# Transposing gathered features two pairs at a time, between sums and units

## The chip, the cores and the metric

The kernel runs on one core of one Trainium2 chip. A core has TensorE for matmuls and transposes (PE in the profile, with its weight loads shown apart as PEld), VectorE (DVE), ScalarE (ACT), GpSimd (POOL), which here issues the indirect gathers, and SyncE (SP). The metric is device time in microseconds (us) of one execution; lower is better. A profiled execution also has a span, from its first to its last instruction.

## The reference, cut to what matters

1024 rows each look up 32 features of 64 numbers. For each of the 496 pairs of different features a 64x64 matrix joins the two, and the results pass through a small network of three layers.

```python
e = jnp.stack([tbl_0[ids[:, 0]], ..., tbl_31[ids[:, 31]]], axis=1)      # (1024, 32, 64)
II, JJ = np.triu_indices(32, k=1)
z = jnp.sum(e, axis=-1)
outer = jnp.einsum('bpd,pde,bpe->bp', e[:, II, :], kernels, e[:, JJ, :])
h = jnp.concatenate([z, outer, dense_ctx], axis=1)
h = jnp.maximum(h @ W_top1 + b_top1, 0.0)
h = jnp.maximum(h @ W_top2 + b_top2, 0.0)
y = h @ W_top3
```

## The kernel before

The 1024 rows are taken in 4 blocks of 256. In each block the 32 features are 16 pairs (feature 2m and 2m+1), so there are 64 pairs in all, numbered 0 to 63 in the order in which they are used. Five kinds of work matter.

- **Gathers.** GpSimd issues 4 indirect gathers for each pair into `x_nat`, which has 8 slots (`X_SLOTS`); a slot is refilled when the pair before in it has been transposed (`s_xt`).
- **A pair.** TensorE transposes the pair's two tiles of 128x128 into the PSUM bank `xt_ps` (line 378), and ScalarE copies them to `x2` (line 301). `x2` holds two blocks.
- **A unit.** Two products T of a feature pair with a matrix of weights, 8 matmul instructions (lines 398 and 400, always in twos that run together on the two halves of the array). The result goes into one of three buffers `t_ps` (`T_SLOTS`), and VectorE multiplies it by `x2` into `prod` (line 352). Unit s waits until VectorE is done with unit s-3. There are 256 units, 64 for each block.
- **A sum round.** 8 matmul instructions (line 416) that add `prod` of two units over the partitions into `z_ps`. There are 128 rounds, and they come in batches of 4, 3, 3, 3, 3 (`SUM_BATCHES`), so a batch of 3 rounds follows each 6 units and a batch of 4 follows 8 units.
- **Embedding sums.** After the last pair of a block, 32 matmuls (line 425) into `xt_ps` that wait for ScalarE's copy of that pair, and a copy by ScalarE (line 313).

A list, `plan`, is made ahead of time by adding up assumed costs. It sets one order of pairs, units, sums and embedding sums, and TensorE and ScalarE both follow it. A pair is put into it as soon as the assumed clock says that its gathers have landed, wherever that falls: between two units or between a sum batch and the next unit:

```python
if pairs < PAIRS and now >= FIRST + EVERY * (pairs + 1) and units >= (pairs // NF - 1) * S:
    plan.append(("pair", pairs))
```

In the text a **cycle** is one run of units with its sum batch, from the first instruction after a batch of sums to the first after the next one. A **boundary** is the place from sums to units, where a cycle begins; a **mid-run** place lies between two units.

Of the kernel before, what the change touches and what calls it, by code (L numbers as in the profile page):

```python
# [4 lines left out]
PART = 128  # L5
# [3 lines left out]
NF = F // 2  # L9
# [83 lines left out]
def build(nc, ids, tables, kmat, dense_t, w1, b1, w2, b2, w3, out):  # L93
# [15 lines left out]
    with ExitStack() as ctx:  # L109
# [57 lines left out]
        def pair_m(n):  # L167
            return n // NF, NF - 1 - n % NF
# [4 lines left out]
        def pairs_needed(s):  # L173
            return s // S * NF + NF - min(a for a, _ in SUPERS[s % S])

        FIRST, EVERY, UNIT, PAIR, ROUND = 8.0, 2.55 * CHUNKS, 0.95, 0.2 * CHUNKS, 1.0
        plan = []
        now, units, rounds, pairs, others, batches = 0.0, 0, 0, 0, 0, 0  # L180
        while units < ALL_S:
            if pairs < PAIRS and now >= FIRST + EVERY * (pairs + 1) and units >= (pairs // NF - 1) * S:
                plan.append(("pair", pairs))
                pairs += 1
                now += PAIR
                if pairs % NF == 0:
                    plan.append(("embedding sums", pairs // NF - 1))
                    now += 4 * ROUND / SUB
            elif pairs_needed(units) <= pairs:
                while others < len(ALL_INNER) and ALL_INNER[others] <= units + OTHER_LEAD and \  # L190
                        pairs_needed(ALL_INNER[others]) <= pairs + 1:
                    plan.append(("other", ALL_INNER[others]))
                    others += 1
                plan.append(("unit", units))
                units += 1
                now += UNIT
                if units - SUM_LAG >= A_ROUND * (rounds + SUM_BATCHES[batches % len(SUM_BATCHES)]):
                    for _ in range(SUM_BATCHES[batches % len(SUM_BATCHES)]):
                        plan.append(("sum", rounds))
                        rounds += 1  # L200
                        now += ROUND
                    batches += 1
            else:
                now = max(now, FIRST + EVERY * (pairs + 1))
        plan.append(("layer 1", 0))
        while rounds < ALL_ROUNDS:
            plan.append(("sum", rounds))
            rounds += 1

# [57 lines left out]
        @block.gpsimd  # L269
        def _(pool):  # L270
            pool.wait_ge(s_const, 1)
            nc.gpsimd.affine_select(out=ident[:, :], in_=ident[:, :], compare_op=ALU.not_equal, fill=1.0,
                                    base=0, pattern=[[-1, PART]], channel_multiplier=1).then_inc(s_ident, 1)
            pool.wait_ge(s_ids, 16)
            for n in range(PAIRS):
                b, m = pair_m(n)
                slot = n % X_SLOTS
                if n >= X_SLOTS:

                    pool.wait_ge(s_xt, n - X_SLOTS + 1)  # L280
                for r in range(2):
                    f = 2 * m + r
                    for c in range(CHUNKS):
                        at = (b * CHUNKS + c) * F + f
                        nc.gpsimd.indirect_dma_start(  # L285
                            x_nat[:, slot, c, D * r:D * r + D], None, tables[f],
                            bass.IndirectOffsetOnAxis(ap=ids_all[:, at:at + 1], axis=0),
                        ).then_inc(s_gather[slot], 16)

        @block.scalar  # L290
        def _(act):
            act.dma_start(ids_all[:, :], ids).then_inc(s_ids, 16)
            for what, n in plan:
                if what == "pair":
                    b, m = pair_m(n)
                    if b >= X_BLOCKS:

                        act.wait_ge(s_prod, (b - X_BLOCKS + 1) * S)
                        act.wait_ge(s_xsum, b - X_BLOCKS + 1)
                    act.wait_ge(s_xt, n + 1)  # L300
                    nc.scalar.copy(x2_of(b)[:, m, :], xt_ps[:, 0:W]).then_inc(s_x2, 1)  # L301
                elif what == "other":
                    b, k = n // S, ALL_INNER.index(n)
                    a = SUPERS[n % S][0][0]
                    act.wait_ge(s_x2, pairs_needed(n) - 1)
                    if k >= O_SLOTS:

                        act.wait_ge(s_t, ALL_INNER[k - O_SLOTS] + 1)
                    nc.scalar.copy(x_other[D:PART, k % O_SLOTS, :, :], x2_of(b)[0:D, a + 1:a + 2 * SUB:2, :])\  # L309
                        .then_inc(s_other, 1)  # L310
                elif what == "embedding sums":
                    act.wait_ge(s_xsum, n + 1)
                    nc.scalar.copy(z_sb[:, LAST_Z, block_cols(n)], xt_ps[:, 0:W]).then_inc(s_zout, 1)
                elif what == "sum" and n % ROUNDS_A_Z == ROUNDS_A_Z - 1:
                    b, gen = n // ROUNDS, n % ROUNDS // ROUNDS_A_Z
                    act.wait_ge(s_sum, n + 1)
                    nc.scalar.copy(z_sb[:, gen * SUB:gen * SUB + SUB, block_cols(b)],  # L317
                                   z_ps[:, :].rearrange("p (j b) -> p j b", b=W)).then_inc(s_zout, 1)
            act.wait_ge(s_small, 48)
            for q, (layer, h, n) in enumerate(LAYERS):  # L320
                if not by_act(q):
                    continue
                act.wait_ge(s_layer, q + 1)
                if layer == 3:
                    nc.scalar.copy(y_sb[0:1, cols(h)], bank(q)[0:1, :]).then_inc(s_hact, 1)
                else:
                    bias, dst = (b1_sb, h1_sb) if layer == 1 else (b2_sb, h2_sb)
                    nc.scalar.activation(dst[:, n, cols(h)], bank(q), RELU, bias=bias[:, n:n + 1]).then_inc(s_hact, 1)
# [36 lines left out]

        @block.tensor
        def _(pe):
            def pair(n):
                b, m = pair_m(n)
                slot = n % X_SLOTS  # L370
                pe.wait_ge(s_gather[slot], GATHERED * (n // X_SLOTS + 1))
                if n > 0:

                    pe.wait_ge(s_x2, n)
                    if n % NF == 0:
                        pe.wait_ge(s_zout, z_done(b - 1, None))
                for c in range(CHUNKS):
                    last = nc.tensor.transpose(xt_ps[:, c * PART:c * PART + PART], x_nat[:, slot, c, :], ident[:, :])  # L378
                last.then_inc(s_xt, 1)

            def unit(s):
                b, units = s // S, SUPERS[s % S]
                if b == 0:
                    for c in range(K_CHUNKS):
                        if s * SUB <= c * K_CHUNK < s * SUB + SUB:
                            pe.wait_ge(s_k[c], 16)
                pe.wait_ge(s_x2, pairs_needed(s))
                if s >= T_SLOTS:
                    pe.wait_ge(s_prod, s - T_SLOTS + 1)
                if units[0][1] is None:  # L390

                    n = ALL_INNER.index(s)
                    pe.wait_ge(s_other, n + 1)
                for j, (a, m) in enumerate(units):
                    k = s % S * SUB + j
                    at = slice(k * PART, k * PART + PART)
                    second = x2_of(b)[D:PART, a, :] if m is not None else x_other[D:PART, n % O_SLOTS, j, :]
                    nc.tensor.matmul(t_ps[:, s % T_SLOTS, j * W:j * W + W], k_sb[0:D, at], x2_of(b)[0:D, a, :],  # L398
                                     start=True, stop=True)
                    last = nc.tensor.matmul(t_ps[:, s % T_SLOTS, HB + j * W:HB + j * W + W], k_sb[D:PART, at], second,  # L400
                                            start=True, stop=True)
                last.then_inc(s_t, 1)
# [16 lines left out]
                last.then_inc(s_sum, 1)  # L419

            def embedding_sums(b):
                pe.wait_ge(s_x2, (b + 1) * NF)
                for m in range(NF):
                    k, c = m // 4, m % 4
                    last = nc.tensor.matmul(xt_ps[ROWS * c:ROWS * c + ROWS, 0:W], selector(k), x2_of(b)[:, m, :],  # L425
                                            start=(k == 0), stop=(k == NF // 4 - 1))
                last.then_inc(s_xsum, 1)
# [25 lines left out]
            pe.wait_ge(s_const, 4)  # L453
            pe.wait_ge(s_ident, 1)
            for what, n in plan:
                if what == "pair":
                    pair(n)
                elif what == "unit":
                    unit(n)
                elif what == "sum":  # L460
# [79 lines left out]
```

## Time and profile before

| what | value |
| --- | --- |
| median of 3 runs | 486.73 us (486.45 to 486.78) |
| the profiled execution's own time | 486.58 us |
| its span | 484.8 us |
| busy: PE, DVE, ACT, POOL | 451.1, 300.4, 45.2, 242.8 us |
| granted TensorE clock, mean | 1.000 |

Busy time counts an engine's instructions once where they overlap. TensorE's matmuls are pipelined, so a busy TensorE is not one at its peak; how far apart two of its instructions start tells more than how long a row of it is.

### The profile page before, as it was taken

How to read it: one execution, taken by the hardware profiler on the slowest of the kernel's cores; microseconds unless marked ns; L12 is line 12 of the kernel's file. 1: busy time of each engine (PE TensorE's matmuls, PEld its weight loads, DVE VectorE, ACT ScalarE, POOL GpSimd, SP SyncE). 2: the span in 40 equal slices, each digit the busy share in tenths (PEclk: the TensorE clock that was granted, in tenths of full speed). 3: DMA queues.
4: the chain of work that ended last, by engine and by line, in shares of the span. 5: the costliest groups of instructions: out<-in, count | busy, mean ns of one | idle time of the engine just before them, and what ended most of it. 6: DMA issues, size and time to landing. Idle time of an engine off the chain costs nothing.

```text
span 484.8 us, 8199 instructions
## 1 busy us (share of the span) xinstructions
PE 451.1 (93%) x3448; PEld 260.9 (54%) x3448; DVE 300.4 (62%) x267; ACT 45.2 (9%) x100; POOL 242.8 (50%) x261
## 2 busy tenths in 40 slices
PE   0178999999999999999999999999999999999997
PEld 0045665656665566556646555665566556553442
DVE  0037687576887568786848867786868778821011
ACT  1010101100111001001110010011100000000111
POOL 5777777777777777777777777760000000000000
PEclk9999999999999999999999999999999999999999
DMA  8961111111111111111111111110000000000000
GB/s 319 386 215 28 28 26 28 29 26 28 27 26 28 28 29 29 28 29 25 28 28 26 28 28 25 28 26 4 1 1 0 1 2 1 1 0 0 1 0 0
DMA packets 11461, 19.35 MB, mean 40 GB/s; under 512 B 4865, under 2 KB 4993, under 8 KB 11298
## 3 DMA queue, kind: packets, MB, share of 16 engines
q0 software_dynamic: 8192, 8.40, 7.5%
q1 hardware_dynamic: 3090, 10.30, 5.6%
q8 instruction: 28, 0.46, 0.4%
q10 hardware_dynamic: 144, 0.13, 0.2%
q14 instruction: 7, 0.06, 0.0%
HBM read 18.81 MB, written 0.00 MB: 39 GB/s over the span
## 4 chain that ended last, share of the span: by engine, by line
PE 57%; POOL 30%; issue 10%; DMA 2%; ACT 0%; DVE 0%; ACTq 0%
POOL x_nat L285 30%; PE t_ps L398 27%; PE z_ps L416 14%; PE t_ps L449 5%; PE t_ps L400 2%; PE t_ps L476 2%; PE xt_ps L378 2%; DMA x_nat<-in_tbl,ids_all 1%; PE xt_ps L449 1%; PE z_ps L449 1%; PE xt_ps L425 1%; DMA ids_all<-in_ids 1%; PE t_ps L485 1%; PE xt_ps L476 1%; ACT x L301 0%
## 5 line engine op out<-in xcount | busy, mean ns | idle before, releaser
L352 DVE TENSOR_TENSOR prod<-t_ps,x 128x1024 f32<-128x1024 f32 x240 | 277.0, 1217 | 119.1 <-PE t_ps L400 119.1
L285 POOL DMA_INDIRECT x_nat<-in_tbl,ids_all x256 | 242.3, 947 | 81.0 <-issue 77.1
L398 PE MATMUL t_ps<-x,k_sb 64*128 64x256 f32 x1024 | 252.9, 390 | 3.1 <-ACT x L301 1.9
L400 PE MATMUL t_ps<-x,k_sb 64*128 64x256 f32 x960 | 240.5, 392 | 0.0
L398 PEld LDWEIGHTS t_ps<-x,k_sb 64*128 64x128 f32 x1024 | 181.4, 188 | 58.2 <-issue 38.3
L400 PEld LDWEIGHTS t_ps<-x,k_sb 64*128 64x128 f32 x960 | 169.6, 188 | 0.0
L416 PE MATMUL z_ps<-prod,select 128*32 128x512 f32 x1024 | 118.2, 596 | 0.0
L416 PEld LDWEIGHTS z_ps<-prod,select 128*32 128x32 f32 x1024 | 29.2, 109 | 66.4 <-issue 42.7
L378 PE MATMUL xt_ps<-ident,x_nat 128*128 128x128 f32 x128 | 29.0, 309 | 26.1 <-DMA x_nat<-in_tbl,ids_all 25.5
L301 ACT COPY x<-xt_ps 128x256 f32<-128x256 f32 x64 | 23.9, 373 | 263.3 <-PE xt_ps L378 253.7
L378 PEld LDWEIGHTS xt_ps<-ident,x_nat 128*128 128x128 f32 x128 | 13.2, 144 | 61.1 <-issue 40.8
L348 DVE TENSOR_TENSOR prod<-t_ps,x 128x1024 f32<-128x1024 f32 x16 | 19.5, 1219 | 14.3 <-PE t_ps L400 14.3
L363 DVE TENSOR_SCALAR k_sb<-t_ps,b_sb 128x512 f32<-128x512 f32 x5 | 3.8, 751 | 37.7 <-PE t_ps L449 25.5
L449 PE MATMUL t_ps<-z_sb,w_sb 128*128 128x512 f32 x60 | 26.2, 594 | 0.0
L449 PEld LDWEIGHTS t_ps<-z_sb,w_sb 128*128 128x128 f32 x60 | 11.3, 190 | 14.7 <-issue 14.7
L400 PE MATMUL t_ps<-x_other,k_sb 64*128 64x256 f32 x64 | 17.5, 394 | 0.0
L317 ACT COPY z_sb<-z_ps 128x512 f32<-128x512 f32 x8 | 4.7, 586 | 134.7 <-PE z_ps L416 134.7
L400 PEld LDWEIGHTS t_ps<-x_other,k_sb 64*128 64x128 f32 x64 | 11.5, 191 | 0.0
L476 PE MATMUL t_ps<-k_sb,w_sb 128*128 128x512 f32 x24 | 10.5, 593 | 0.0
L309 ACT COPY x_other<-x 64x512 f32<-64x512 f32 x16 | 9.8, 616 | 0.4
L425 PE MATMUL xt_ps<-x,select 128*32 128x256 f32 x128 | 7.7, 382 | 2.0 <-ACT x L301 2.0
L476 PEld LDWEIGHTS t_ps<-k_sb,w_sb 128*128 128x128 f32 x24 | 4.6, 190 | 5.7 <-issue 5.7
(25 smaller groups left out, 35.8 us busy)
## 6 DMA issues: line engine op xcount, KB each, us to landing
k_sb<-in_kmat SPq DMA_DIRECT2D x16, 512.0 KB, 10.5
x_nat<-in_tbl,ids_all POOLq DMA_INDIRECT x256, 2.4
w_sb<-in_w SPq DMA_DIRECT2D x1, 1280.0 KB, 15.1
w_sb<-in_w SPq DMA_DIRECT2D x1, 512.0 KB, 15.5
ids_all<-in_ids ACTq DMA_DIRECT2D x1, 128.0 KB, 3.8
z_sb<-in_dense_t SPq DMA_DIRECT2D x2, 32.0 KB, 1.7
b_sb<-in_b SPq DMA_DIRECT2D x1, 2.0 KB
b_sb<-in_b SPq DMA_DIRECT2D x1, 1.0 KB
```

The lines of the kernel that those rows point to most:

```text
L285: nc.gpsimd.indirect_dma_start(x_nat[:, slot, c, D * r:D * r + D], None, tables[f], bass.IndirectOffsetOnAxis(ap=ids_all[:, at:at + 1], ax ...
L301: nc.scalar.copy(x2_of(b)[:, m, :], xt_ps[:, 0:W]).then_inc(s_x2, 1)
L309: nc.scalar.copy(x_other[D:PART, k % O_SLOTS, :, :], x2_of(b)[0:D, a + 1:a + 2 * SUB:2, :])\
L348: nc.vector.tensor_tensor(dst, src, xj, ALU.mult).then_inc(s_prod, 1)
L352: last = nc.vector.tensor_tensor(dst[:, :, at:at + n, :], src[:, :, at:at + n, :], xj, ALU.mult)
L378: last = nc.tensor.transpose(xt_ps[:, c * PART:c * PART + PART], x_nat[:, slot, c, :], ident[:, :])
L398: nc.tensor.matmul(t_ps[:, s % T_SLOTS, j * W:j * W + W], k_sb[0:D, at], x2_of(b)[0:D, a, :], start=True, stop=True)
L400: last = nc.tensor.matmul(t_ps[:, s % T_SLOTS, HB + j * W:HB + j * W + W], k_sb[D:PART, at], second, start=True, stop=True)
L416: last = nc.tensor.matmul(z_ps[ROWS * c:ROWS * c + ROWS, :], selector(k), prod[:, s % P_SLOTS, c % 2 * HB:c % 2 * HB + HB], start=(k == 0) ...
L425: last = nc.tensor.matmul(xt_ps[ROWS * c:ROWS * c + ROWS, 0:W], selector(k), x2_of(b)[:, m, :], start=(k == 0), stop=(k == NF // 4 - 1))
L449: last = nc.tensor.matmul(bank(q), w1_sb[:, zt, n * PART:n * PART + PART], z_sb[:, zt, cols(h)], start=(zt == order[0][0]), stop=(zt == or ...
L476: last = nc.tensor.matmul(bank(q), w2_sb[:, k, n * PART:n * PART + PART], h1_sb[:, k, cols(h)], start=(k == 0), stop=(k == N1 - 1))
```

## The change

Pairs are now put into the order in groups of up to two (`SUB` is 2), and only at a boundary, or where the next unit could not run without them. A group writes its pairs side by side into the 512 columns of `xt_ps`, and one copy by ScalarE takes the group to `x2`. The semaphores `s_xt` and `s_x2` count groups and not pairs, and `groups_until(n)` turns a count of pairs into one of groups. Two of the assumed costs change as well. No gather, unit, sum or transpose is added or removed.

```diff
-        FIRST, EVERY, UNIT, PAIR, ROUND = 8.0, 2.55 * CHUNKS, 0.95, 0.2 * CHUNKS, 1.0
+        FIRST, EVERY, UNIT, PAIR, ROUND = 7.0, 2.5 * CHUNKS, 0.95, 0.2 * CHUNKS, 1.0
...
         while units < ALL_S:
-            if pairs < PAIRS and now >= FIRST + EVERY * (pairs + 1) and units >= (pairs // NF - 1) * S:
-                plan.append(("pair", pairs))
-                pairs += 1
-                now += PAIR
+            here = 0
+            while here < SUB and (here == 0 or (pairs + here) % NF) and pairs + here < PAIRS and \
+                    now >= FIRST + EVERY * (pairs + here + 1) and units >= ((pairs + here) // NF - 1) * S:
+                here += 1
+            if here and (between or pairs_needed(units) > pairs):
+                plan.append(("pairs", (pairs, here)))
+                group_of += [group_of[-1] + 1 if group_of else 0] * here
+                pairs += here
+                now += PAIR * here
+                between = False
...
+        def groups_until(n):
+
+            return group_of[n - 1] + 1
...
-                    pool.wait_ge(s_xt, n - X_SLOTS + 1)
+                    pool.wait_ge(s_xt, groups_until(n - X_SLOTS + 1))
...
-                    act.wait_ge(s_xt, n + 1)
-                    nc.scalar.copy(x2_of(b)[:, m, :], xt_ps[:, 0:W]).then_inc(s_x2, 1)
+                    act.wait_ge(s_xt, groups_until(first + here))
+                    nc.scalar.copy(x2_of(b)[:, m:m + here, :], xt_ps[:, 0:here * W].rearrange("p (m b) -> p m b", b=W))\
+                        .then_inc(s_x2, 1)
...
-            def pair(n):
-                b, m = pair_m(n)
-                slot = n % X_SLOTS
-                pe.wait_ge(s_gather[slot], GATHERED * (n // X_SLOTS + 1))
-                if n > 0:
-
-                    pe.wait_ge(s_x2, n)
-                    if n % NF == 0:
-                        pe.wait_ge(s_zout, z_done(b - 1, None))
-                for c in range(CHUNKS):
-                    last = nc.tensor.transpose(xt_ps[:, c * PART:c * PART + PART], x_nat[:, slot, c, :], ident[:, :])
+            def pairs(first, here):
+                if first > 0:
+
+                    pe.wait_ge(s_x2, groups_until(first))
+                    if first % NF == 0:
+                        pe.wait_ge(s_zout, z_done(first // NF - 1, None))
+                for n in range(first, first + here):
+                    slot = n % X_SLOTS
+                    pe.wait_ge(s_gather[slot], GATHERED * (n // X_SLOTS + 1))
+
+                    at = (first + here - 1 - n) * W
+                    for c in range(CHUNKS):
+                        last = nc.tensor.transpose(xt_ps[:, at + c * PART:at + c * PART + PART], x_nat[:, slot, c, :],
+                                                   ident[:, :])
                 last.then_inc(s_xt, 1)
```

The order of TensorE, first place: the cycle that begins after the units 0 to 48. `xt_ps<-ident,x_nat` are transposes, `t_ps<-x,k_sb` unit matmuls (four rows make a unit, each of two instructions on the chip), `z_ps<-prod,select` sums. Before, pair 19 stands at the boundary and pair 20 two units later:

```order
221 L416 MATMUL z_ps<-prod,select 32x512 x12
222 L378 MATMUL xt_ps<-ident,x_nat 128x128 x2
223 L398 MATMUL t_ps<-x,k_sb 128x256
224 L400 MATMUL t_ps<-x,k_sb 128x256
225 L398 MATMUL t_ps<-x,k_sb 128x256
226 L400 MATMUL t_ps<-x,k_sb 128x256
227 L398 MATMUL t_ps<-x,k_sb 128x256
228 L400 MATMUL t_ps<-x,k_sb 128x256
229 L398 MATMUL t_ps<-x,k_sb 128x256
230 L400 MATMUL t_ps<-x,k_sb 128x256
231 L378 MATMUL xt_ps<-ident,x_nat 128x128 x2
232 L398 MATMUL t_ps<-x,k_sb 128x256
```

The same place on TensorE in the changed kernel, with the same units behind the boundary:

```order
216 L436 MATMUL z_ps<-prod,select 32x512 x12
217 L397 MATMUL xt_ps<-ident,x_nat 128x128 x4
218 L418 MATMUL t_ps<-x,k_sb 128x256
219 L420 MATMUL t_ps<-x,k_sb 128x256
220 L418 MATMUL t_ps<-x,k_sb 128x256
221 L420 MATMUL t_ps<-x,k_sb 128x256
```

Two pairs (here 16 and 17) now stand together at the boundary, and the six units that follow are not interrupted. Between pair 7 and unit 195 there are 29 cycles in either kernel, with the same units and sums: 24 of 6 units and 3 sum rounds, 5 of 8 and 4. Before, 26 of them open with a pair and 31 pairs stand mid-run; unit 195 opens the cycle behind them with no pair ahead of it. In the changed kernel 26 boundaries have two pairs, 4 have one (pairs 7, 9, 14 and 15), and one pair (8) is left mid-run, ahead of the unit that needs it; the last group (62 and 63) and the last embedding sums stand right ahead of unit 195. From unit 195 on both orders are the same.

Second place: ScalarE's order from the same stretch on, before (`x<-xt_ps` is the copy of pairs to `x2`):

```order
13 L301 COPY x<-xt_ps 128x256 x7
14 L309 COPY x_other<-x 64x512
15 L301 COPY x<-xt_ps 128x256
16 L309 COPY x_other<-x 64x512
17 L301 COPY x<-xt_ps 128x256
18 L317 COPY z_sb<-z_ps 128x2x256
```

And on ScalarE in the changed kernel:

```order
13 L317 COPY x<-xt_ps 128x512 x2
14 L326 COPY x_other<-x 64x512
15 L317 COPY x<-xt_ps 128x512
16 L326 COPY x_other<-x 64x512
17 L334 COPY z_sb<-z_ps 128x2x256
18 L317 COPY x<-xt_ps 128x512 x2
```

One copy of 512 columns stands where two of 256 stood; the copies for `x_other` and `z_sb` keep their order.

## Rows read from the trace of the kernel before

**Rows 1.** The page: TensorE's busy time, and its granted clock in 40 slices.
```profile
PE 451.1 (93%) x3448; PEld 260.9 (54%) x3448; DVE 300.4 (62%) x267; ACT 45.2 (9%) x100; POOL 242.8 (50%) x261
PEclk9999999999999999999999999999999999999999
```

**Rows 2.** TensorE's timeline behind the last pair: start us, us, what.
```profile
340.51 0.48 PE L398 MATMUL t_ps<-x,k_sb 64*128 64x256 f32 x1
...
352.29 0.48 PE L398 MATMUL t_ps<-x,k_sb 64*128 64x256 f32 x1
...
369.62 0.48 PE L398 MATMUL t_ps<-x,k_sb 64*128 64x256 f32 x1
```

**Rows 3.** TensorE's timeline, the cycle with pairs 19 and 20.
```profile
109.95 0.44 PE L378 MATMUL xt_ps<-ident,x_nat 128*128 128x128 f32 x2
110.31 0.48 PE L398 MATMUL t_ps<-x,k_sb 64*128 64x256 f32 x1
...
111.93 0.38 PE L398 MATMUL t_ps<-x,k_sb 64*128 64x256 f32 x1
...
112.24 0.44 PE L378 MATMUL xt_ps<-ident,x_nat 128*128 128x128 f32 x2
112.61 0.48 PE L398 MATMUL t_ps<-x,k_sb 64*128 64x256 f32 x1
...
116.30 2.78 PE L416 MATMUL z_ps<-prod,select 128*32 128x512 f32 x24
119.01 0.33 PE L378 MATMUL xt_ps<-ident,x_nat 128*128 128x128 f32 x1
```

**Rows 4.** VectorE's timeline: the run of rows 3, then one without a pair.
```profile
111.57 6.91 DVE L352 TENSOR_TENSOR prod<-t_ps,x 128x1024 f32<-128x1024 f32 x6 [2.15 <-PE t_ps L400]
...
362.21 6.88 DVE L352 TENSOR_TENSOR prod<-t_ps,x 128x1024 f32<-128x1024 f32 x6 [1.78 <-PE t_ps L400]
```

**Rows 5.** TensorE's timeline: pair 37 at a boundary, 38 one unit later, 39.
```profile
200.16 0.44 PE L378 MATMUL xt_ps<-ident,x_nat 128*128 128x128 f32 x2
...
201.59 0.44 PE L378 MATMUL xt_ps<-ident,x_nat 128*128 128x128 f32 x2
...
209.49 0.44 PE L378 MATMUL xt_ps<-ident,x_nat 128*128 128x128 f32 x2
```

**Rows 6.** Pair 37 closer: its two weight loads, its second transpose alone, the next unit.
```profile
200.16 0.20 PEld L378 LDWEIGHTS xt_ps<-ident,x_nat 128*128 128x128 f32 x2 [0.84 <-issue]
...
200.33 0.27 PE L378 MATMUL xt_ps<-ident,x_nat 128*128 128x128 f32 x1
...
200.53 0.48 PE L398 MATMUL t_ps<-x,k_sb 64*128 64x256 f32 x1
```

**Rows 7.** TensorE's timeline: pair 31, its block's embedding sums, the next unit.
```profile
167.35 0.44 PE L378 MATMUL xt_ps<-ident,x_nat 128*128 128x128 f32 x2
168.25 1.93 PE L425 MATMUL xt_ps<-x,select 128*32 128x256 f32 x32 [0.46 <-ACT x L301]
170.11 0.48 PE L398 MATMUL t_ps<-x,k_sb 64*128 64x256 f32 x1
```

**Rows 8.** TensorE's timeline at pair 7 and the unit that needs it.
```profile
48.71 0.44 PE L378 MATMUL xt_ps<-ident,x_nat 128*128 128x128 f32 x2
49.61 0.48 PE L398 MATMUL t_ps<-x,k_sb 64*128 64x256 f32 x1 [0.46 <-ACT x L301]
```

**Rows 9.** ScalarE's timeline: a copy of 256 columns, and one of 512.
```profile
110.42 0.37 ACT L301 COPY x<-xt_ps 128x256 f32<-128x256 f32 x1 [6.39 <-PE xt_ps L378]
...
387.08 0.59 ACT L317 COPY z_sb<-z_ps 128x512 f32<-128x512 f32 x1 [44.69 <-PE z_ps L416]
```

**Rows 10.** GpSimd's last gather (timeline), the gathers' landing (page), waits from 48 to 330 us.
```profile
323.94 0.95 POOL L285 DMA_INDIRECT x_nat<-in_tbl,ids_all  x1 [0.30 <-issue]
...
x_nat<-in_tbl,ids_all POOLq DMA_INDIRECT x256, 2.4
...
PEld xt_ps L378 <- DMA x_nat<-in_tbl,ids_all: 8.4, 14, 0.8
```

More of the change, by code:

```diff
@@ L174, in pairs_needed @@
             return s // S * NF + NF - min(a for a, _ in SUPERS[s % S])
-        FIRST, EVERY, UNIT, PAIR, ROUND = 8.0, 2.55 * CHUNKS, 0.95, 0.2 * CHUNKS, 1.0
+        FIRST, EVERY, UNIT, PAIR, ROUND = 7.0, 2.5 * CHUNKS, 0.95, 0.2 * CHUNKS, 1.0
         plan = []
         now, units, rounds, pairs, others, batches = 0.0, 0, 0, 0, 0, 0
+        between = True
+        group_of = []
         while units < ALL_S:
-            if pairs < PAIRS and now >= FIRST + EVERY * (pairs + 1) and units >= (pairs // NF - 1) * S:
-                plan.append(("pair", pairs))
-                pairs += 1
-                now += PAIR
+            here = 0
[8 more added lines that the diff above has]
+                between = False
                 if pairs % NF == 0:
@@ L189, in build @@
             elif pairs_needed(units) <= pairs:
+                between = False
                 while others < len(ALL_INNER) and ALL_INNER[others] <= units + OTHER_LEAD and \
@@ L202, in build @@
                     batches += 1
+                    between = True
             else:
@@ L293, in _ @@
             for what, n in plan:
-                if what == "pair":
-                    b, m = pair_m(n)
+                if what == "pairs":
+                    first, here = n
+                    b, m = pair_m(first + here - 1)
                     if b >= X_BLOCKS:
@@ L304, in _ @@
                     a = SUPERS[n % S][0][0]
-                    act.wait_ge(s_x2, pairs_needed(n) - 1)
+                    act.wait_ge(s_x2, groups_until(pairs_needed(n) - 1))
                     if k >= O_SLOTS:
@@ L367, in _ @@
         def _(pe):
-            def pair(n):
-                b, m = pair_m(n)
-                slot = n % X_SLOTS
-                pe.wait_ge(s_gather[slot], GATHERED * (n // X_SLOTS + 1))
-                if n > 0:
-                    pe.wait_ge(s_x2, n)
-                    if n % NF == 0:
-                        pe.wait_ge(s_zout, z_done(b - 1, None))
-                for c in range(CHUNKS):
-                    last = nc.tensor.transpose(xt_ps[:, c * PART:c * PART + PART], x_nat[:, slot, c, :], ident[:, :])
+            def pairs(first, here):
[10 more added lines that the diff above has]
+                                                   ident[:, :])
                 last.then_inc(s_xt, 1)
@@ L386, in unit @@
                             pe.wait_ge(s_k[c], 16)
-                pe.wait_ge(s_x2, pairs_needed(s))
+                pe.wait_ge(s_x2, groups_until(pairs_needed(s)))
                 if s >= T_SLOTS:
@@ L421, in embedding_sums @@
             def embedding_sums(b):
-                pe.wait_ge(s_x2, (b + 1) * NF)
+                pe.wait_ge(s_x2, groups_until((b + 1) * NF))
                 for m in range(NF):
@@ L455, in _ @@
             for what, n in plan:
-                if what == "pair":
-                    pair(n)
+                if what == "pairs":
+                    pairs(*n)
                 elif what == "unit":
```

## The prediction

> **What bounds the kernel now.** I began with the page. TensorE is busy for 93% of the span, at the full granted clock in every slice [rows 1], so the question is what its order costs, and only its timeline tells that, from start to start.
>
> Behind the last pair the timeline shows cycles with nothing in them but units and sums. One of 8 units and 4 rounds takes 352.29 - 340.51 = 11.78 us; the two of 6 and 3 that follow take 17.33 together, 8.665 each [rows 2]. These are my base prices. The 29 cycles from pair 7 to unit 195 (24 and 5 of them) would by these take 24 x 8.665 + 5 x 11.78 = 266.9 us. They took from 48.71 to 340.51, 291.8 us [rows 2, 8]. So all that pairs, embedding sums and waits cost TensorE in this stretch is 24.9 us, and the change can touch little else: ahead of pair 7 and from unit 195 on the order stays.
>
> **What a pair costs at each place.** At a boundary: from its first transpose to the unit's first matmul there pass 200.53 - 200.16 = 0.37 us [rows 5, 6], and sums hand over to a transpose as they do to a unit, so 0.37 is the whole price. Mid-run it looks dearer: 0.31 from the last unit matmul (111.93) to the transpose (112.24), where matmuls in a run start about 0.22 apart, 0.37 to the next unit, and 0.10 again in that unit's first step: some 0.57 of TensorE's time [rows 3]. But the cycle with pairs 19 and 20 took 119.01 - 109.95 = 9.06, which is the base, 0.37 for pair 19, and 0.03 for pair 20 [rows 2, 3]. VectorE says where the rest went: its six products took 6.91 us with the pair in the run and 6.88 without [rows 4]. They come back to back, about 1.13 apart, while units come every 0.87, and with three buffers TensorE waits for VectorE late in the run. A pair in the middle fills that wait. Only near an end of the run does it stick out: with pair 38 one unit behind the boundary the cycle took 9.33, so there a mid-run pair costs 0.30 [rows 5].
>
> Of the 24.9 us, 26 boundary pairs at 0.37 take 9.6. An embedding sum takes from 167.35 to 170.11, 2.76 with its pair, 2.39 without it; four take 9.6 [rows 7]. The unit behind pair 7 waits for ScalarE's copy, and 0.90 passes in place of 0.37: 0.5 more [rows 8]. That leaves 5.2 us for 31 mid-run pairs and every wait for a gather: 0.17 each. This is what the change can win at most by clearing the runs.
>
> **The change part by part.**
> - *Removed:* 31 mid-run pairs with their waits, -5.2 us.
> - *Added at boundaries:* 4 more of them have a pair, 4 x 0.37 = 1.5. 26 get a second one. No row shows four transposes in a line. The nearest is the step from first to second inside a pair: 200.33 - 200.16 = about 0.165 [rows 6]. Two more such steps make 0.33 for a second pair. The step is the same operation behind itself, so I take it as the bound from below; from above, 0.57, a whole switch, as if the wait for the second pair's gathers between them emptied the pipeline. I take 0.33, since waits that are already met cost nothing inside a run of units: 26 x 0.33 = 8.6. At a boundary nothing hides it: behind the sums VectorE has finished, and its next product starts only after the first unit (2.15 and 1.78 us idle in rows 4), so all later products move too.
> - *Pair 8* now stands right ahead of the unit that needs it, five units into its run: the step of 0.90 of pair 7 plus 0.20 for the switches, less the 0.27 that the cover gave pair 38 (0.57 - 0.30): 0.8 [rows 3, 5, 8].
> - *The copies.* A copy of 512 columns takes 0.59, one of 256 takes 0.37 [rows 9]. ScalarE is busy for 9% of the span [rows 1]; what it saves there is off the path. The price shows where TensorE waits for the copy: three of the four embedding sums now follow a double copy, 3 x 0.22 = 0.6. Elsewhere the first unit that needs the newest group comes at least a unit later, which covers the longer copy.
> - *Later transposes, longer held slots.* Pair 63's gathers land at 323.94 + 0.95 + about 1.4 = 326.3 (2.4 from issue) [rows 10], and by the sum below its group starts near 343.5, 17 us later. A gather waits for the slot of the pair eight before, 8 x 4 gathers at 1.25 us (0.95 and the 0.30 between them [rows 10]) or 40 us earlier, of which about 6 go to its own issue and landing. 17 fits in the 34 left, so GpSimd isn't held up, and from about pair 16 on TensorE meets no wait for a gather.
>
> Sum: -5.2 + 1.5 + 8.6 + 0.8 + 0.6 = **+6.3 us**. The profiled span of 484.8 becomes 491.1 and its time 486.58 becomes 492.9; the median of the runs is 0.15 above the profiled time, so I predict 493.0.
>
> A rule of the Trainium skill speaks against the price of the second pair. In rows 6 the two weight loads together take 0.20 us, so the second begins while the first transpose is still running. "TensorE: Matmul & The Clock Gate" (Part 3, what overlaps and what doesn't) has it that a weight load overlaps a running matmul only when it goes to other row groups, and these transposes use all rows. By the rule each step would be the 0.20 that lies between the second transpose and the next unit, 0.40 for a second pair, and the sum 8.1 us. The trace disagrees with the rule for transposes in a row, so I keep 0.33. I give the rule's result, 494.8, a chance of 0.15; it lies inside my range.
>
> **Rivals.**
> - *The runs were the price (faster).* If a mid-run pair truly cost 0.57, clearing 31 would give 17.7 and the added 11.5 would leave -6.2: 480.5 us. TensorE's own starts speak for it [rows 3], VectorE's six products against it [rows 4]. It decides if the runs are not paced by VectorE: the cover has to be below 0.2 on average.
> - *Waits for gathers (no change).* Weight loads of transposes stood idle until a gather landed for 8.4 us over 14 times [rows 10]. If that were all lost time on top of the 5.2, the change would come out at -2; but the 5.2 is measured on the cycles and has the waits in it, and much of each idle piece is the switch itself. The same result, within 0.2% of before (about what a measurement of this kernel can tell from no change), needs a second pair at about 0.10, six tenths of one step for both transposes.
> - *A second pair is a whole switch (slower still).* At 0.57, 26 x 0.24 = 6.2 more: 499.2. For it: a wait for the second pair's gathers stands between the transposes, a place that no row shows. Against it: waits between units inside a run leave no gap.
>
> **How the numbers follow.** The forecast 0.86 (0.71 at 0.165 a step and 0.15 at 0.20, the step between a second transpose and the next unit in rows 6); the runs as price 0.05; no change 0.04; a whole switch 0.05. That gives faster 0.05, same 0.04, slower 0.91. The range is the forecast's own: from below, the sum without pair 8 and the longer copies (+4.9) less 1 us for the rounding of 31 small prices: 490.6. From above, a second pair at 0.45, half-way to the whole switch (+3.1): 496.2. What lies outside is 0.14 and some of the edges of the forecast.
>
> **What would show it.** Right: cycles with two pairs at the boundary at 8.665 + 0.70 = 9.37, six products at 6.88, the step from second to third transpose near 0.165, unit 195 near 346.8, and from there the same distance to the end. Wrong: a cycle at or below 9.06, or idle time of TensorE ahead of group copies or gathers behind pair 16.

## The result, and the profile after

The changed kernel takes 490.81 us (median of 4 runs, 490.32 to 490.95) against 486.69 for the kernel before (the three runs above and a fourth): the ratio of the two is 1.008, with a 95% interval of 1.0068 to 1.0092. It is slower by about 4.1 us, as forecast in sign and cause, but by less than the 6.3 of the sum, so that it lies at the very low end of the range given.

The page of the changed kernel shows TensorE as busy as it was, at the full clock [rows 1], and ScalarE with fewer instructions:

```profile
span 488.9 us, 8131 instructions
PE 454.6 (93%) x3448; PEld 263.8 (54%) x3448; DVE 299.7 (61%) x267; ACT 41.4 (8%) x74; POOL 242.6 (50%) x261
PEclk9999999999999999999999999999999999999999
```

TensorE's timeline of the changed kernel at one boundary with two pairs (start us, us, what). The rows x3, x2 and x1 are of stretches that begin later, so that they show where the second, the third and the fourth start:

```profile
120.00 0.33 PE L397 MATMUL xt_ps<-ident,x_nat 128*128 128x128 f32 x1
...
129.25 0.65 PE L397 MATMUL xt_ps<-ident,x_nat 128*128 128x128 f32 x4
129.41 0.49 PE L397 MATMUL xt_ps<-ident,x_nat 128*128 128x128 f32 x3
129.52 0.38 PE L397 MATMUL xt_ps<-ident,x_nat 128*128 128x128 f32 x2
129.63 0.27 PE L397 MATMUL xt_ps<-ident,x_nat 128*128 128x128 f32 x1
129.83 0.48 PE L418 MATMUL t_ps<-x,k_sb 64*128 64x256 f32 x1
```

The cycle from 120.00 to 129.25 takes 9.25 us; the one with pairs 19 and 20 took 9.06 before [rows 3]. Over the base of 8.665 [rows 2], a cycle of 6 units without a pair, it is 0.585 longer, the time from the first transpose to the unit (129.83 - 129.25). The steps are 0.16, 0.11 and 0.11: only the first is that of [rows 6]. VectorE's timeline of the changed kernel shows the six products of the run from 120.00 on:

```profile
121.84 6.88 DVE L369 TENSOR_TENSOR prod<-t_ps,x 128x1024 f32<-128x1024 f32 x6 [2.37 <-PE t_ps L420]
```

6.88 us without a pair in the run, as in the second row of [rows 4], and the idle time ahead of it has grown from 2.15 to 2.37. TensorE's timeline at pair 7, at the last group and at unit 195, and what its transposes and embedding sums waited for between 60 and 345 us (us in total, times, longest):

```profile
49.20 0.44 PE L397 MATMUL xt_ps<-ident,x_nat 128*128 128x128 f32 x2
...
341.38 0.66 PE L397 MATMUL xt_ps<-ident,x_nat 128*128 128x128 f32 x4
342.79 1.93 PE L445 MATMUL xt_ps<-x,select 128*32 128x256 f32 x32 [0.75 <-ACT x L317]
344.65 0.48 PE L418 MATMUL t_ps<-x,k_sb 64*128 64x256 f32 x1
...
PEld xt_ps L397 <- issue: 23.5, 28, 0.8
PE xt_ps L445 <- ACT x L317: 2.6, 4, 0.8
```

From pair 7 to unit 195 there pass 344.65 - 49.20 = 295.45 us, 3.65 more than the 291.80 of before. No transpose waits for a gather in this stretch any more [rows 10]; the last group starts 15 us after its gathers landed. The remaining 0.49 us of these two executions lies ahead of pair 7 (49.20 against 48.71 in [rows 8]), where both orders are the same; in other profiled executions with the same order up to there pair 7 started between 48.40 and 49.49.

### The profile page after: what moved, and what is told of

It reads as the page before. It is cut to its first block, busy times and chain, and to the rows that moved or that the text cites. A ratio compares the mean times of both kernels' runs of the same rounds, so it can differ in the third digit from the quotient of the medians.

```text
span 488.9 us, 8131 instructions
## 1 busy us (share of the span) xinstructions
PE 454.6 (93%) x3448; PEld 263.8 (54%) x3448; DVE 299.7 (61%) x267; ACT 41.4 (8%) x74; POOL 242.6 (50%) x261
## 4 chain that ended last, share of the span: by engine, by line
PE 92%; POOL 3%; DMA 2%; issue 2%; ACT 1%; DVE 0%; ACTq 0%
PE t_ps L418 48%; PE z_ps L436 24%; PE t_ps L469 5%; PE t_ps L420 5%; PE xt_ps L397 4%; POOL x_nat L300 3%; PE t_ps L496 2%; PE xt_ps L445 2%; DMA x_nat<-in_tbl,ids_all 1%; PE xt_ps L469 1%; PE z_ps L469 1%; DMA ids_all<-in_ids 1%; PE t_ps L505 1%; PE xt_ps L496 1%; ACT x L317 1%
## 5 line engine op out<-in xcount | busy, mean ns | idle before, releaser
L418 PE MATMUL t_ps<-x,k_sb 64*128 64x256 f32 x1024 | 257.1, 391 | 4.0 <-ACT x L317 1.9
L420 PE MATMUL t_ps<-x,k_sb 64*128 64x256 f32 x960 | 245.2, 394 | 0.0
L397 PE MATMUL xt_ps<-ident,x_nat 128*128 128x128 f32 x128 | 23.2, 297 | 25.2 <-DMA x_nat<-in_tbl,ids_all 25.2
L317 ACT COPY x<-xt_ps 128x512 f32<-128x512 f32 (+1 forms) x38 | 19.7, 519 | 256.8 <-PE xt_ps L397 256.7
```

The costliest lines, as they stand in the source:

```text
L317: nc.scalar.copy(x2_of(b)[:, m:m + here, :], xt_ps[:, 0:here * W].rearrange("p (m b) -> p m b", b=W))\
L397: last = nc.tensor.transpose(xt_ps[:, at + c * PART:at + c * PART + PART], x_nat[:, slot, c, :], ident[:, :])
```

## The experiments

The theory: VectorE paces a run of units, so TensorE has spare time inside a run and none at a boundary, and a pair moved from run to boundary becomes visible. The rivals: the group itself costs (its longer copy, its counting), wherever it stands; or the later place of the pairs in the order costs.

**Taking the cover away.** Both kernels with half of VectorE's work, the same edit in each:

```diff
+            nc.vector.memset(prod[:, :, :], 0.0).then_inc(s_const, 1)
+            dve.wait_ge(s_const, 5)
...
-                    nc.vector.tensor_tensor(dst, src, xj, ALU.mult).then_inc(s_prod, 1)
+                    nc.vector.tensor_tensor(dst[..., 0:W // 2], src[..., 0:W // 2], xj[..., 0:W // 2],
+                                            ALU.mult).then_inc(s_prod, 1)
...
-                        last = nc.vector.tensor_tensor(dst[:, :, at:at + n, :], src[:, :, at:at + n, :], xj, ALU.mult)
+                        last = nc.vector.tensor_tensor(dst[:, :, at:at + n, 0:W // 2], src[:, :, at:at + n, 0:W // 2],
+                                                       xj[..., 0:W // 2], ALU.mult)
```

Of the kernel before:

> The kernel before, with VectorE multiplying only the first half of the columns of each unit (the rest of prod is set to zero once at the start, so half of the products are left out). VectorE then no longer paces a run of units. The cover theory: a run of 6 units and its sums drops from 8.66 to about 8.1 us where no pair stands in it, but a cycle with a boundary pair and a mid-run pair stays near 9.05, since the mid-run pair now costs its full 0.57 us; the whole kernel is about 7 us faster than before (479 to 481). The rival, that the group itself and its longer copy are the cost wherever it stands, says nothing on this run alone.

Of the changed kernel:

> The changed kernel with the same half of the products left out. The cover theory: with no cover to lose, the change now pays, because 31 mid-run pairs at 0.57 give way to second pairs at 0.22: a cycle with two pairs takes about 8.7 us, and this kernel is 5 to 10 us faster than the halved kernel before, not slower (470 to 476; it may run into the landing of the last gathers at 326 us). The rival, that the double copy, the counting by groups or the later order is the cost: this kernel stays 3 to 5 us slower than the halved kernel before.

Measured: 478.81 us (ratio to the kernel before 0.9838, 0.9822 to 0.9855) and 469.11 us (0.965, 0.9632 to 0.9668), both just below the figures expected. Without cover the change is worth -9.7 us instead of +4.1: its sign turns. Both halved kernels also run ahead of their gathers: from the lengths of all their cycles I estimate that waits for gathers take 3.9 us in the first and 3.2 in the second, so some 0.6 of the 9.7 is not the switches. Cycles that no such wait touches show the cover by itself. TensorE's timeline of the halved kernel before, a cycle without and one with two pairs, and two of VectorE's products in the latter:

```profile
349.40 0.48 PE L402 MATMUL t_ps<-x,k_sb 64*128 64x256 f32 x1
...
357.50 0.48 PE L402 MATMUL t_ps<-x,k_sb 64*128 64x256 f32 x1
...
109.22 0.44 PE L382 MATMUL xt_ps<-ident,x_nat 128*128 128x128 f32 x2
111.52 0.44 PE L382 MATMUL xt_ps<-ident,x_nat 128*128 128x128 f32 x2
118.25 0.33 PE L382 MATMUL xt_ps<-ident,x_nat 128*128 128x128 f32 x1
...
110.84 0.69 DVE L355 TENSOR_TENSOR prod<-t_ps,x 128x512 f32<-128x512 f32 x1 [3.45 <-PE t_ps L404]
111.70 0.69 DVE L355 TENSOR_TENSOR prod<-t_ps,x 128x512 f32<-128x512 f32 x1 [0.17 <-PE t_ps L404]
```

A product takes 0.69 us and VectorE waits for TensorE behind each. The bare cycle is 8.10 us (it was 8.665), but the one with pairs is 9.03 (it was 9.06): a mid-run pair now costs 9.03 - 8.10 - 0.37 = 0.56, the whole switch. The halved changed kernel has a cycle of 8.68:

```profile
115.77 0.66 PE L401 MATMUL xt_ps<-ident,x_nat 128*128 128x128 f32 x4
...
124.45 0.33 PE L401 MATMUL xt_ps<-ident,x_nat 128*128 128x128 f32 x1
```

That is 8.10 and the same 0.58 for two pairs: a group at a boundary costs the same with cover elsewhere or without.

**Moving the groups, and nothing else.** Groups of two after the third unit of a run, and after the first (1 in place of 3):

```diff
-        between = True
+        since = 0
+        placed = False
...
-            if here and (between or pairs_needed(units) > pairs):
+            if here and (since == 3 and not placed or pairs_needed(units) > pairs):
...
-                between = False
+                placed = True
...
-                between = False
+                placed = False
...
+                since += 1
...
-                    between = True
+                    since = 0
```

> The changed kernel with its groups of two moved: not at the boundary but after the third unit of a run. Copies, group counts and assumed costs are those of the changed kernel. The cover theory: such a group takes TensorE 0.10 + 0.585 + 0.10 = 0.78 us, of which a run of 6 units covers up to 0.57 (the difference between 8.66 and six units at TensorE's own pace), so the cycle falls from 9.25 to about 8.9, and the kernel is 5 to 8 us faster than the changed one and 3 to 6 us faster than the kernel before (480 to 484). The rival, that grouping costs wherever it stands: it stays slower than before (489 to 492).

> The groups of two moved to the place after the first unit of a run (with three units it is the run before this one). The cover theory: with one unit done VectorE soon runs dry behind the group, so most of the cover is lost: a cycle takes about 9.1 us (8.88 after three units, 9.25 at the boundary), and the kernel 487 to 490. The rival, that any place inside a run is as good, because what costs is the boundary: 480 to 482.

Measured: 480.87 us after three units (ratio 0.988, 0.9863 to 0.9896), faster than both kernels; 490.42 us after one (1.0079, 1.0062 to 1.0096), a little above what was expected. TensorE's timeline after three units, then VectorE's:

```profile
109.42 0.48 PE L420 MATMUL t_ps<-x,k_sb 64*128 64x256 f32 x1
...
112.21 0.66 PE L399 MATMUL xt_ps<-ident,x_nat 128*128 128x128 f32 x4
112.80 0.48 PE L420 MATMUL t_ps<-x,k_sb 64*128 64x256 f32 x1
...
118.30 0.48 PE L420 MATMUL t_ps<-x,k_sb 64*128 64x256 f32 x1
...
110.67 6.88 DVE L371 TENSOR_TENSOR prod<-t_ps,x 128x1024 f32<-128x1024 f32 x6 [2.01 <-PE t_ps L422]
```

The cycle takes 8.88 us, 0.21 over the base for two pairs, and VectorE's six products still stand back to back in 6.88. So VectorE no longer sets this cycle: the group takes TensorE the 0.78 us of the expectation, and the run spares it 0.57 (8.665 - 8.10). After one unit the products don't stand back to back:

```profile
111.51 0.48 PE L420 MATMUL t_ps<-x,k_sb 64*128 64x256 f32 x1
...
120.70 0.48 PE L420 MATMUL t_ps<-x,k_sb 64*128 64x256 f32 x1
...
112.77 1.23 DVE L371 TENSOR_TENSOR prod<-t_ps,x 128x1024 f32<-128x1024 f32 x1 [1.78 <-PE t_ps L422]
114.42 5.75 DVE L371 TENSOR_TENSOR prod<-t_ps,x 128x1024 f32<-128x1024 f32 x5 [0.43 <-PE t_ps L422]
```

VectorE stands idle for 0.43 us behind the first product, and the cycle takes 9.19. The same groups, copies and counts cost 0.21, 0.52 or 0.585 a cycle by where they stand. That rules out the group as the cost.

**The assumed costs alone**, on the kernel before with its single pairs:

```diff
-        FIRST, EVERY, UNIT, PAIR, ROUND = 8.0, 2.55 * CHUNKS, 0.95, 0.2 * CHUNKS, 1.0
+        FIRST, EVERY, UNIT, PAIR, ROUND = 7.0, 2.5 * CHUNKS, 0.95, 0.2 * CHUNKS, 1.0
```

> The kernel before with only the two assumed costs of the change (7.0 and 2.5 in place of 8.0 and 2.55), so that single pairs come earlier in the order. The cover theory: most mid-run pairs still stand in cover, but pairs that come before their gathers have landed make TensorE wait; 487 to 493, with waits for gathers at pairs from 17 on in the trace. If the later order of pairs were what costs in the changed kernel, this opposite shift would be faster than before.

Measured: 492.39 us (1.0118, 1.0101 to 1.0135). Pairs that come earlier stand ahead of their gathers. The waits from 48 to 330 us, and one of them in TensorE's timeline:

```profile
PEld xt_ps L378 <- DMA x_nat<-in_tbl,ids_all: 21.7, 30, 1.5
...
225.84 0.44 PE L378 MATMUL xt_ps<-ident,x_nat 128*128 128x128 f32 x2 [0.80 <-DMA x_nat<-in_tbl,ids_all]
```

There were 8.4 us over 14 times in [rows 10]. So an earlier place of single pairs costs, and this run alone can't say what a later one does, since the waits would hide a gain. The runs with moved groups say it: behind pair 15 the groups after three units stand two units later in the order than those after one unit, with the same assumed costs, and that kernel is some 9.5 us faster. A later place is not what costs. In the changed kernel these same costs do no harm, because its groups wait for a boundary and have their gathers long landed.

**The copy.** Two copies of 256 columns for a group:

```diff
-                    nc.scalar.copy(x2_of(b)[:, m:m + here, :], xt_ps[:, 0:here * W].rearrange("p (m b) -> p m b", b=W))\
-                        .then_inc(s_x2, 1)
+                    for k in range(here):
+                        last = nc.scalar.copy(x2_of(b)[:, m + k, :], xt_ps[:, k * W:k * W + W])
+                    last.then_inc(s_x2, 1)
```

> The changed kernel with two copies of 256 columns in place of one of 512; the group is announced by the second. The cover theory: copies are off the path except ahead of three embedding sums, where two copies take some 0.1 to 0.2 us longer: within 0.7 us of the changed kernel (490.5 to 491.6). The rival, that the copy's form is what costs or saves: over 1 us off.

Measured: 490.77 us (1.0084, 1.0067 to 1.0101), the same as the changed kernel. Its last embedding sums waited 0.81 us for the copy where the changed kernel's waited 0.75. The one copy in place of two gains nothing that shows.

**The price of a transpose.** Each pair transposed twice:

```diff
-                    for c in range(CHUNKS):
+                    for c in [*range(CHUNKS), *range(CHUNKS)]:
```

> The changed kernel with each pair transposed twice in a row into the same place (the second time only overwrites the same numbers). A group of two then has eight transposes. If a transpose behind another starts 0.109 us after it, as the changed kernel's trace shows, a boundary with two pairs costs 0.585 + 4 x 0.109 = 1.02 us, and the kernel is 26 x 0.44 + some 1 us for single pairs = 12 to 13 us slower than the changed one (502 to 504). If the step is the 0.165 of the prediction, 17 to 19 us slower (508 to 510); if 0.20, 21 to 23 us.

Measured: 503.87 us (1.0348, 1.033 to 1.0365), 13.1 above the changed kernel, where a step of 0.11 was to give 12 to 13 and one of 0.165 17 to 19. TensorE's timeline at a boundary with two pairs:

```profile
132.93 1.09 PE L397 MATMUL xt_ps<-ident,x_nat 128*128 128x128 f32 x8
133.96 0.48 PE L418 MATMUL t_ps<-x,k_sb 64*128 64x256 f32 x1
```

1.03 us for eight transposes and 0.585 for four: 0.11 for each one more.

**A version that beats both.** The groups after three units, with costs that bring the last pair later:

```diff
-        FIRST, EVERY, UNIT, PAIR, ROUND = 7.0, 2.5 * CHUNKS, 0.95, 0.2 * CHUNKS, 1.0
+        FIRST, EVERY, UNIT, PAIR, ROUND = 8.0, 2.6 * CHUNKS, 0.95, 0.2 * CHUNKS, 1.0
```

> Groups of two after three units, with the assumed costs 8.0 and 2.6, so that pair 62 keeps its place and pair 63 with its embedding sums comes a cycle later. In the run with 7.0 and 2.5, TensorE stood 1.5 us for the last gather. The cover theory: that wait goes, a single pair in a second run costs nothing there, and the kernel is 1 to 2 us faster (479 to 480).

Measured: 479.58 us (0.9851, 0.9834 to 0.9867), 7.1 us or 1.5% faster than the kernel before and 11.2 faster than the changed one. A single pair in a run, in its timeline (322.84 to 331.51), costs 0.00 over the base:

```profile
322.84 0.48 PE L420 MATMUL t_ps<-x,k_sb 64*128 64x256 f32 x1
...
325.64 0.44 PE L399 MATMUL xt_ps<-ident,x_nat 128*128 128x128 f32 x2
...
331.51 0.48 PE L420 MATMUL t_ps<-x,k_sb 64*128 64x256 f32 x1
```

## Why the prediction was right in its cause and wrong in its size

- **The cover was right,** and it set the sign. A pair two units into a run costs 0.03 where VectorE paces the run and 0.56 where it doesn't (the halved kernel before). The rival that saw the runs as the price named its own condition, cover gone, and under it the change is worth -9.7 us (-6.2 by its sum).
- **The second pair was mis-sized: this is the step that failed.** The prediction took two more steps of 0.165 (0.33) and called that the bound from below, since the step was "the same operation behind itself". The step from first to second was not typical of transposes in a line. The trace shows 0.11 for the second to third and the third to fourth transpose; only the first to second is 0.165. A second pair costs 0.585 - 0.37 = 0.215, and 26 of them 5.6 us in place of 8.6. That is 3.0 of the 6.3; with it the sum is +3.3, against the 3.65 measured from pair 7 to unit 195. The 0.165 comes back where a third transpose had to wait for its gather (last section), so it belongs to a start behind other work or a wait and not to the first pair; why it is longer was not tried. The price for each place above did not depend on it.
- **That the median lies in the range is luck.** With the 3.65 us of this stretch alone it would be 486.73 + 3.65 = 490.4, below the range's 490.6; what lifts it to 490.81 lies, by the profiled executions, ahead of pair 7, where the change moves nothing. Of the signs named, the six products (6.88) and the distance from unit 195 to the end (144.3 us in both) came out; the cycle with two pairs was 9.25 and not 9.37, and unit 195 came at 344.65 and not 346.8.
- **The rule weighed in the prediction** ("TensorE: Matmul & The Clock Gate" of the Trainium skill, Part 3: a weight load overlaps a running matmul only in other row groups) would have given 0.20 a step. The trace and the doubled transposes disagree with it further than the prediction did: 0.11.
- **Pair 8** was priced at 0.8 besides pair 7's wait; the cycle from 49.20 to 59.52 took 10.32, which is the base, 0.37, the same 0.53 at pair 7, and 0.76. Right.
- **Copies and embedding sums:** sums behind a double copy were priced at 2.39 + 0.22 = 2.61 besides their group; at the last of the three, from 341.38 to 344.65, there pass 3.27, or 2.69 besides the 0.585. Right within 0.1.
- **Slots and gathers:** no wait for a gather behind pair 10, and the last group starts 15 us after its landing (17 forecast). Right.
- **Between +3.3 and 3.65:** the 5.2 us that the prediction took away as mid-run pairs and waits were what its other prices left over, so they held some time that belongs to neither and that stayed. Not every cycle of 8 units has the 11.78 of [rows 2]: the one from 386.94 to 398.81 in the kernel before, also without a pair, takes 11.87. In the changed kernel three such cycles exceed their base and pairs by 0.08 to 0.14 (87.05 to 99.33: 12.28 in place of 12.15), 0.3 us together. The three embedding sums behind double copies exceed 2.39 by 0.8 together, where the sum had 0.6. These 0.5 us cover the 0.35, within the rounding of the prices; what lengthens the cycles of 8 units was not tried.
- **Left open:** the other 0.5 us by which the medians differ. In the two profiled executions it lies ahead of pair 7, where the orders are the same and the start of pair 7 ranges over 1.1 us between executions; whether it is chance was not tried.

## What to carry to other kernels

Price an edit in the place where it stands: the same four transposes cost 0.21 us in the middle of a run that another engine paces and 0.585 at its edge, though TensorE's own instructions look cheaper at the edge. To find the cover, compare whole cycles with and without the operation. The pacing engine's run beside them shows whether that engine ran dry (0.43 us of idle time in it, after one unit), but not the price: with the groups after three units its run takes the same 6.88 us as in the bare cycle, and the cycle is still 0.21 us longer, because the group takes more than the run can spare. Grouping two pairs and putting both into the cover beat both kernels; single pairs that all stand in the cover were not tried.

## What the runs showed of the hardware

- Transposes of 128x128 in fp32 that follow each other start 0.11 us apart, but the second starts 0.165 behind the first (129.25 to 129.83 in the changed kernel, and the doubled transposes). A wait on a semaphore that is already met, between the second and the third, adds nothing. Where that wait was not met, the step from the third to the fourth is 0.165 again: in the two profiles below the second pair of a group waited for its gather, and its row is 0.44 us long like that of a pair alone, which is 0.165 and the 0.27 of one transpose.
- TensorE's clock fell behind waits in the middle of a busy kernel, in one execution and not in another with the same waits. In the profiled execution of the groups after three units (482.55 us, its others 480.81 to 480.87) TensorE waited for the last gather and then for the copy, 1.07 and 0.75 us idle on either side of one pair. The embedding sums behind it took 3.60 us in place of 1.93. By the windows of this execution (PE, PEld, DVE, ACT and POOL busy, then the granted clock as a share) the clock was at half, 1.2 of 2.4 GHz, for most of 4 us:

```profile
326.24 0.44 PE L399 MATMUL xt_ps<-ident,x_nat 128*128 128x128 f32 x2 [1.07 <-DMA x_nat<-in_tbl,ids_all]
327.43 3.60 PE L447 MATMUL xt_ps<-x,select 128*32 128x256 f32 x32 [0.75 <-ACT x L319]
...
328.00:332.00 4.00, 4.00 (x42) 2.03 (x33) 0.00 (x0) 0.90 (x2) 0.00 (x0) 0.63 0.02 4
332.00:336.00 4.00, 4.00 (x42) 1.96 (x38) 3.49 (x3) 0.09 (x1) 0.00 (x0) 1.00 0.05 8
```

The halved changed kernel came to its last pair with the same two waits, 1.06 and 0.75 us, and its embedding sums took 1.93: the granted clock there was 1.00 from 324 to 332 us. So these waits alone don't decide it; what does was not tried.

```profile
325.82 0.44 PE L401 MATMUL xt_ps<-ident,x_nat 128*128 128x128 f32 x2 [1.06 <-DMA x_nat<-in_tbl,ids_all]
327.01 1.93 PE L449 MATMUL xt_ps<-x,select 128*32 128x256 f32 x32 [0.75 <-ACT x L317]
```
